# Ordering expert tiles by token group and spreading the final sum over the tile stage

**Profile.** The page is one execution under the profiler, slowest core; times in us unless marked ns, Lnnn a source line. Parts: engine busy times, 40 slices in busy tenths (PEclk is TensorE's granted clock), DMA queues, the critical chain, the costliest instruction groups (busy, mean ns, idle before and its releaser), DMA issues.

```text
span 414.7 us, 10289 instructions
## 1 busy us (share of the span) xinstructions
PE 315.8 (76%) x3281; PEld 236.1 (57%) x3281; DVE 256.7 (62%) x880; ACT 250.9 (61%) x589; POOL 211.6 (51%) x258
## 2 busy tenths in 40 slices
PE   5676998989898999989693700999999999991000
PEld 1353465748576666757472500899899899980000
DVE  2554377899989989898784282344444444440865
ACT  9253578787897978888765610466666666660000
POOL 8154234233584757577637672277677677673000
PEclk9799799999999999999986765799999999997555
DMA  6624555554656363647666856466666666623999
GB/s 201 216 58 112 112 108 119 116 109 86 138 142 162 112 178 77 165 87 187 145 175 178 212 195 252 120 183 170 180 180 188 174 170 189 169 60 77 397 399 344
DMA packets 76900, 68.89 MB, mean 166 GB/s; under 512 B 41002, under 2 KB 65967, under 8 KB 76720
## 3 DMA queue, kind: packets, MB, share of 16 engines
q1 hardware_dynamic: 65008, 43.76, 43.0%
q0 software_dynamic: 7296, 20.02, 13.2%
q10 hardware_dynamic: 4544, 4.46, 3.1%
HBM read 35.36 MB, written 30.62 MB: 159 GB/s over the span
## 4 chain that ended last, share of the span: by engine, by line
issue 22%; PE 20%; POOL 18%; DVE 12%; DMA 10%; ACT 8%; SPq 4%; DVEq 2%; POOLq 1%; ACTq 1%
POOL y_d L555 11%; POOL routed L516 4%; SPq L416 4%; DMA arena<-y_d 4%; PE bank L1239 2%; PE bank L1267 2%; PE bank L1303 2%; PE bank L1150 2%; DMA routed<-hrow,posi 2%; PE bank L1173 2%; PE bank L1252 2%; PE bank L1188 2%; DMA qT<-in_L_cond_weights,ids 1%; ACT cen L601 1%; ACT cen L592 1%
## 5 line engine op out<-in xcount | busy, mean ns | idle before, releaser
L555 POOL DMA_INDIRECT y_d<-cen,di x79 | 77.7, 983 | 47.2 <-issue 33.4
L516 POOL DMA_INDIRECT routed<-hrow,posi x64 | 64.4, 1007 | 17.9 <-issue 16.5
L1095 DVE SCALAR_TENSOR_TENSOR kT<-kT,hrow,bank 128x96 f32<-128x96 f32 x79 | 24.8, 314 | 71.0 <-ACT kT L775 71.0
L1409 PE MATMUL bank<-arena,qT 128*128 x316 | 66.6, 334 | 0.0
L497 POOL TENSOR_TENSOR sc<-sc,mx 128x512 f32<-128x512 f32 x28 | 29.5, 1052 | 44.5 <-DVE mx L900 44.2
L1409 PEld LDWEIGHTS bank<-arena,qT 128*128 128x128 f32 x316 | 51.1, 195 | 0.3 <-issue 0.2
L1419 PE MATMUL bank<-arena,sc 96*128 x158 | 47.3, 381 | 0.0
L1403 PE MATMUL bank<-ident,hrow 128*128 128x128 f32 x158 | 31.4, 281 | 18.6 <-DMA hrow<-routed 18.5
L780 ACT ACTIVATE cen<-bank 128x256 f32<-128x256 f32 x79 | 30.3, 384 | 23.6 <-PE bank L1419 23.5
L770 ACT ACTIVATE qT<-bank 128x256 f32<-128x256 f32 x79 | 29.9, 378 | 19.6 <-PE bank L1403 19.6
L1403 PEld LDWEIGHTS bank<-ident,hrow 128*128 128x128 f32 x158 | 22.6, 144 | 27.1 <-DMA hrow<-routed 19.1
(11 more groups left out here) (178 smaller groups left out, 697.8 us busy)
## 6 DMA issues: line engine op xcount, KB each, us to landing
hrow<-routed SPq DMA_DIRECT2D x79, 129.0 KB, 2.4
arena<-y_d SPq DMA_DIRECT2D x16, 512.0 KB, 12.4
v_d<-v_sb SPq DMA_DIRECT2D x8, 544.0 KB, 3.9
vx<-v_d SPq DMA_DIRECT2D x32, 136.0 KB
X<-in_x SPq DMA_DIRECT2D x8, 512.0 KB, 3.5
out_x<-X ACTq DMA_DIRECT2D x16, 256.0 KB, 8.5
arena<-kT SPq DMA_DIRECT2D x60, 64.0 KB
arena<-in_L_ffn_gate_w SPq DMA_DIRECT2D x4, 384.0 KB, 3.8
```

The costliest lines, as they stand in the source:

```text
L516: g_.indirect_dma_start(routed, bass.IndirectOffsetOnAxis(ap=posi[g % 2][:, t, k:k + 1], axis=0), hrow[:, g % 2, t, k, :], None).then_inc( ...
L555: g_.indirect_dma_start(y_d, bass.IndirectOffsetOnAxis(ap=di[:, n:n + 1], axis=0), ye[n], None, bounds_check=Y_ROWS - 1, oob_is_err=False) ...
L1095: v.scalar_tensor_tensor(out=hh[n % 2], in0=sg[n % 2], scalar=xe[n][:, D + 1:D + 2], in1=bank[2 + n % 2][:, F:2 * F], op0=ALU.mult, op1=AL ...
L1409: last = t_.matmul(bank[2 + n][:, 0:2 * F], xeT[n][:, c, :], gu[:, c, bass.ds(expert(k - 1), 1), :].rearrange("p o f -> p (o f)"), start=( ...
```

**Timings so far.**

| | us |
|---|---|
| time, median of 3 runs (lowest to highest) | 416.59 (415.45 to 418.47) |
| the profiled execution's own time | 416.47 |
| span of its profile | 414.7 |
| PE, DVE, ACT, POOL busy | 315.8, 256.7, 250.9, 211.6 |
| tile stage, first row load to the last store of rows landed | 256.4 to 378.8 |
| final sum | 378.8 to 414.7 |

**Computes.**

```
x = x + attn(cond(x, ids0, w1), wq, wk, wv, wp)
h = cond2(x, ids1, w2)                           # [128, 32, 256]
probs = softmax(h @ router_w)                    # 16 experts
weights, idx = top_k(probs, 2); weights /= sum(weights)
g = h @ gate_w[e];  u = h @ up_w[e]              # [256, 96] for each expert e
expert_out[e] = (silu(g) * u) @ down_w[e]        # [96, 256]
out = x + sum over the 2 chosen experts of weight * expert_out[e]
```

**Patch.** The counts of each group are kept, and the tiles are put in order of the group in which their first row was written, and within a group by expert. After group g is routed at most `begun_by(g)` tiles have begun, that is 8(g+1)+15, so the two pieces of the final sum of that group need only that many tiles stored. SyncE issues a piece's load 12 or 14 steps of its own tile loop after that count and its store 18 or 20 steps after; VectorE adds 9 and 10 (or 11 and 12) steps after it, one addition to a step. Stores of the output move from ScalarE's queue to SyncE's, and the 16 separate buffers of the final sum become 6. The tables are made from 128 cells (group by expert) with one tile on each partition instead of 79 by 16 elements on all partitions; a transpose and a matmul on TensorE bring them to one partition. Part of that work is moved ahead into the loop over groups.

```diff
+FIN_BUFS = 6
+CELLS = GROUPS * E
+FIN_LOAD = 12
+FIN_ADD = 9
+FIN_STORE = 18
...
-    filled = sb("filled", [P, E])
+    filled = sb("filled", [P, GROUPS + 1, E])
...
-    fin = [arena[:, i * FIN_WORDS:(i + 1) * FIN_WORDS].rearrange("p (t k d) -> p t k d", t=TF, k=TOPK) for i in range(FIN)]
+    fin = [arena[:, PAD_AT + i * FIN_WORDS:PAD_AT + (i + 1) * FIN_WORDS].rearrange("p (t k d) -> p t k d", t=TF, k=TOPK) for i in range(FIN_BUFS)]
...
+    def all_put(eng, n):
+
+        for j in range(DEEP):
+            eng.wait_ge(y_put[j], 16 * ((n - j + DEEP - 1) // DEEP))
+
+    def begun_by(g):
+
+        return (TOPK * GT * (g + 1) + E * (P - 1)) // P
+
+    def fin_at(q):
+
+        return begun_by(q * TF // TG)
...
-            def load_rows(k, j, i, row):
-                if isinstance(k, int) and k >= EXPERT_TILES:
-                    return
+            def load_row(k, row):
                 since(sp, hh_ok, k, DEEP)
-                sp.dma_start(xe[j], routed[bass.ds(row[j], P), :]).then_inc(xe_in[j], 16)
-
-            tiles(sp, load_rows, first_rows)
-
-            for j in range(DEEP):
-                sp.wait_ge(y_put[j], 16 * ((EXPERT_TILES - j + DEEP - 1) // DEEP))
-
-            for q in range(FIN):
-                sp.dma_start(fin[q], y_v[:, q * TF:(q + 1) * TF, :, :]).then_inc(fin_in[q], 16)
+                sp.dma_start(xe[k % DEEP], routed[bass.ds(row, P), :]).then_inc(xe_in[k % DEEP], 16)
+
+            def load_fin(q):
+
+                all_put(sp, fin_at(q))
+                if q >= FIN_BUFS:
+                    sp.wait_ge(fin_ok, q - FIN_BUFS + 1)
+                sp.dma_start(fin[q % FIN_BUFS], y_v[:, q * TF:(q + 1) * TF, :, :]).then_inc(fin_in[q], 16)
+
+            def store_out(q):
+
+                sp.wait_ge(fin_ok, q + 1)
+                sp.dma_start(out_v[:, q * TF:(q + 1) * TF, :], X[:, q * TF:(q + 1) * TF, :]).then_inc(out_put, 16)
+
+            rows = first_rows(0)
+            for i_ in range(2):
+                sp.wait_ge(scattered[i_], 16 * TOPK * TILES // 2)
+            sp.wait_ge(padded, 16)
+
+            for k in range(EXPERT_TILES + FIN_LOAD + FIN_STORE + 2):
+                if k < EXPERT_TILES:
+                    if k and k % DEEP == 0:
+                        rows = first_rows(k // DEEP)
+                    load_row(k, rows[k % DEEP])
+                for q in range(FIN):
+                    if k == fin_at(q) + FIN_LOAD + 2 * (q % (TG // TF)):
+                        load_fin(q)
+                    if k == fin_at(q) + FIN_STORE + 2 * (q % (TG // TF)):
+                        store_out(q)
...
+            def table_constants():
+
+                g_.iota(tile_no[:, :], [[1, EXPERT_TILES]], base=0, channel_multiplier=0, allow_small_or_imprecise_dtypes=True)
+                g_.iota(part_no[:, :], [[0, 1]], base=0, channel_multiplier=1, allow_small_or_imprecise_dtypes=True)
+                for i in range(2):
+                    g_.memset(cum[i][:, :, :], 0.0)
+                g_.memset(begun[:, 0, :], 0.0)
+                g_.memset(past[:, 0:1], 1.0)
+                for i in range(PACK):
+                    g_.memset(place_of[:, :, i:i + 1], float(E ** i))
+                for jumps, one in ((row_jump, float(PITCH)), (expert_jump, 1.0)):
+                    g_.memset(jumps[:, :, 1:E], one)
+                    g_.memset(jumps[:, 1:GROUPS, 0:1], (1 - E) * one)
+                    g_.memset(jumps[:, 0, 0:1], 0.0)
+                pool.drain()
+                g_.affine_select(out=place_of[:, :, :], in_=place_of[:, :, :], compare_op=ALU.is_equal, fill=0.0, base=0, pattern=[[-PACK, WORDS], [-1, PACK]],
+                                 channel_multiplier=1).then_inc(table_ok, 1)
...
+                if it == 3:
+                    table_constants()
...
-            for q in range(FIN):
-                act.wait_ge(fin_ok, q + 1)
-                act.dma_start(out_v[:, q * TF:(q + 1) * TF, :], X[:, q * TF:(q + 1) * TF, :]).then_inc(out_put, 16)
...
+            def count_tiles(g0, g1):
+
+                n = g1 - g0
+                new, old = begun[:, g0 + 1:g1 + 1, :], begun[:, g0:g1, :]
+                v.scalar_tensor_tensor(out=new, in0=filled[:, g0 + 1:g1 + 1, :], scalar=1.0 / P, in1=up[:, :].unsqueeze(1).to_broadcast([P, n, E]), op0=ALU.mult, op1=ALU.add)
+                dve.drain()
+                v.tensor_scalar(new, new, MAGIC, None, ALU.add)
+                dve.drain()
+                v.tensor_scalar(new, new, MAGIC, None, ALU.subtract)
+                dve.drain()
+                v.tensor_tensor(cum[0][:, g0:g1, E // 2:], new, old, ALU.subtract)
+                flat = begun[:, :, :].rearrange("p g e -> p (g e)")
+                jumps = jump[:, :, :].rearrange("p g e -> p (g e)")
+                v.tensor_tensor(jumps[:, g0 * E:g1 * E], flat[:, g0 * E:g1 * E], flat[:, (g0 + 1) * E - 1:(g1 + 1) * E - 1], ALU.subtract)
+                dve.drain()
+                v.scalar_tensor_tensor(out=jump[:, g0:g1, :], in0=jump[:, g0:g1, :], scalar=float(P), in1=row_jump[:, g0:g1, :], op0=ALU.mult, op1=ALU.add)
+                for i, step_ in enumerate((1, 2, 4)):
+                    v.tensor_tensor(cum[(i + 1) % 2][:, g0:g1, E // 2:], cum[i % 2][:, g0:g1, E // 2:], cum[i % 2][:, g0:g1, E // 2 - step_:E // 2 + E - step_], ALU.add)
+                    dve.drain()
+                for g in range(g0, g1):
+                    a, b = cum[1][:, g, E // 2:], cum[1][:, g, 0:E]
+                    if g == 0:
+                        v.tensor_tensor(ends[:, g, :], a, b, ALU.add)
+                    else:
+                        v.scalar_tensor_tensor(out=ends[:, g, :], in0=a, scalar=ends[:, g - 1, E - 1:E], in1=b, op0=ALU.add, op1=ALU.add)
+                    dve.drain()
+
+            def prepare_tables():
+
+                dve.wait_ge(table_ok, 1)
+                v.tensor_scalar(up[:, :], expert_no[:, :], -float(PITCH) / P, (P - 1) / 2 / P, ALU.mult, ALU.add)
+                with nc.allow_low_precision(reason="one whole number below 2**24 and zeros"):
+                    v.tensor_reduce(word_of[:, :], place_of[:, :, :], AX.X, ALU.add)
+                v.tensor_tensor(sel[:, :], eighth[:, :], expert_no[:, :], ALU.mult)
+                dve.drain()
+                v.tensor_reduce(pad_at[:, 2:3], sel[:, :], AX.X, ALU.add)
+                dve.drain()
+                v.scalar_tensor_tensor(out=pad_at[:, 0:1], in0=pad_at[:, 2:3], scalar=-float(P), in1=pad_at[:, 0:1], op0=ALU.mult, op1=ALU.add)
+
+            def number_pads():
+
+                dve.wait_ge(pad_ok, 1)
+                v.tensor_scalar(pad[:, :, D], pad_no[:, :], pad_at[:, 0:1], None, ALU.add)
+
+            def place_pads():
+
+                v.tensor_tensor(sel[:, :], eighth[:, :], filled[:, GROUPS, :], ALU.mult)
+                dve.drain()
+                v.tensor_reduce(pad_at[:, 1:2], sel[:, :], AX.X, ALU.add)
+                dve.drain()
+                v.tensor_tensor(pad_i[:, :], pad_at[:, 1:2], pad_at[:, 0:1], ALU.add).then_inc(padi_ok, 1)
+
+            def make_tables():
+
+                total = ends[:, GROUPS - 1, E - 1:E]
+                every_end = ends[:, :, :].rearrange("p g e -> p (g e)")
+                v.scalar_tensor_tensor(out=my_no[:, :], in0=part_no[:, :], scalar=total, in1=part_no[:, :], op0=ALU.is_lt, op1=ALU.mult)
+                v.tensor_scalar(live[:, :], tile_no[:, :], total, float(Y_ROWS), ALU.is_ge, ALU.mult)
+                dve.drain()
+                v.tensor_scalar(past[:, 1:CELLS], every_end[:, 0:CELLS - 1], my_no[:, :], None, ALU.is_le)
+                dve.drain()
+                v.tensor_tensor(passed_by[0][:, :], past[:, :], jump[:, :, :].rearrange("p g e -> p (g e)"), ALU.mult)
+                v.tensor_tensor(passed_by[1][:, :], past[:, :], expert_jump[:, :, :].rearrange("p g e -> p (g e)"), ALU.mult)
+                dve.drain()
+                v.tensor_reduce(my_row[:, :], passed_by[0][:, :], AX.X, ALU.add)
+                dve.drain()
+                v.scalar_tensor_tensor(out=my_row[:, :], in0=my_no[:, :], scalar=float(P), in1=my_row[:, :], op0=ALU.mult, op1=ALU.add).then_inc(my_row_ok, 1)
+                v.tensor_reduce(my_expert[:, :], passed_by[1][:, :], AX.X, ALU.add).then_inc(my_expert_ok, 1)
+                dve.wait_ge(row_ready, 1)
+                v.tensor_copy(first_row[:, :], ps_pt[0:1, 0:EXPERT_TILES]).then_inc(first_row_ok, 1)
+                dve.wait_ge(words_ready, 1)
+                v.tensor_copy(expert_of[:, :], ps_o[0:1, 0:WORDS]).then_inc(expert_ok, 1)
...
+                if it == GROUPS + 2:
+                    number_pads()
...
+                if it == GROUPS:
+                    prepare_tables()
...
                 step_o(it - 2)
+                if it == GROUPS + 1:
+                    count_tiles(0, GROUPS - 1)
                 norm_o(it - 1, 0)
...
```

(134 more changed lines are left out.)

**Forecast.** The prediction took the tile stage as bound by TensorE and the final sum after it by DMA. Its terms: 416.6 − 25 (tail) + 3 (late loads) + 1 (table work) = 395.6 us; it predicted 395.5 us, range 389 to 404.

**After the run.** Faster: a run takes 5.6% less time than it did.

| | before | after |
|---|---|---|
| time, median (lowest to highest), us | 416.58 (415.35 to 418.58), 10 runs | 393.57 (391.41 to 397.83), 10 runs |
| ratio | | 0.944 (95% interval 0.941 to 0.947) |
| span of the profile, us | 414.7 | 390.3 |
| first row load issued, us from the start | 256.44 | 254.51 |
| start of the last scatter of tile rows | 376.72 | 379.03 |

Times are medians of all executions; ratios, their intervals and comparisons leave out executions in a slower state, such as the one of 397.83 us here and one of 395.89 us further down.

What follows compares the result with a forecast made beforehand.

Steps and rivals of the forecast that it cites:

- The tail: After the last tile rows land: two load issues, a landing, two additions and a store, 10 to 11 us, removing about 25.
- DMA under the tiles: In the tile stage: fourteen pieces, 11 MB, take 30 us of all DMA engines against 33 us idle, a close fit.
- The additions in VectorE's idle time: In the tile stage: an addition of 0.69 us fits into VectorE's idle 0.78 us of each 1.41 us tile.
- Late loads: In the tile stage: a piece's load landing after some four tiles, 5.6 us, holds VectorE, then TensorE; 3 us charged.
- Tables: Before the first row load: smaller tables gain nothing; their work moved into the group loop costs about 1 us.
- The strongest way to end slower: In the tile stage: saturated DMA adds 0.6 us to each of 52 tiles, 31 us, about 424; slower by over 1%: 0.02.

**Why the prediction was right.**

The forecast was 395.5 us, between 389 and 404. The kernel took 393.57 us, 5.6% under the 416.58 of before.

**Main cause.** The final sum had been a stage of its own behind the last tile, bound by DMA. Twelve of its sixteen pieces are now loaded and added while TensorE works on tiles, and two more are added by 378.6 us, before the last scatter starts. From the start of the last scatter to the end of the span the kernel took 38.0 us and now takes 11.3. With the new order and the new tables but the final sum whole at the end again, the kernel took 416.07 us, against 391.91 for the changed one on the same chip: 24.2 us are the move alone.

**The tail, forecast at 10 to 11 us once the last rows have landed (25 us saved).** Measured: 9.2 us, from 381.09 to 390.3, so 26.7 saved. The terms named add up to 11.1, and the measured ones differ. The two issues of 512 KB loads were put at 1.86 us each, 3.7 in all, read off a row of the old queue of sixteen loads; now such an issue took 0.38 us in the median, and only the first load's landing, 3.6 us after its issue at 381.29 where 3 were assumed, lies ahead of the additions. Two additions of 0.69 us were counted, but both pieces wait for the last rows: four additions run from 384.88 to 387.71, 2.8 us. From there to the end, for the last store, it took 2.6 us, where 3 were assumed. That the sum comes within 2 us is partly luck: the issues were counted too high and the additions and the load too low, and the errors cancelled in part.

**DMA under the tiles, forecast to fit closely.** It fits. With the additions and stores two tiles later DMA moved 300 GB/s at a share of 0.93 between 300 and 340 us, TensorE was busy 40.00 of those 40 us, and the tile stage took 120.0 us, against 120.3 before the change. What the crowd costs is time to landing. Between 300 and 366 us the median row load of a tile took 2.4 us from issue to landing before and 5.1 now (4.5 in another execution). It is issued up to 8 tiles ahead, and TensorE has no wait for one in that stretch. The Trainium skill, page DMA: Bandwidth & Descriptors, section Queues, rings and completion order, states that on each DMA engine the descriptors of one ring are consumed in ring order; row loads and the pieces' loads are all issued by SyncE, and their longer landings here agree with that, though no run put them on different queues to show it. GpSimd's scatters, which SyncE does not issue, took longer too, 3.2 us in the median before and 4.9 now, but 3.3 in the other execution, so what part of the delay is the shared queue stays open.

**The additions in VectorE's idle time, forecast to fit.** They do: an addition took 0.69 us, and VectorE had 0.78 us of idle time a tile. With the additions two tiles later, twelve of the sixteen pieces were still added under the tiles, and the stage did not grow.

**Late loads, forecast at 3 us.** This was the right mechanism and near the right size. The room was put at four tiles, 5.6 us, from a load's issue to its first addition. For the first piece of each pair it was less: 4.3 to 4.7 us from the issue to the point at which VectorE stood ready, while these loads took 5.3 to 6.0 us. So each of the six waited, for 0.6 to 1.3 us. Earlier loads, the other way to give them room, were not tried. The stage grew by 4.2 us in the profiled execution, all of it in five scatters that came late behind an addition waiting for its load; in two others with the additions at the same place it grew by 2.5 and 4.7. Additions and stores two tiles later took these late scatters away, and by the ratios the time fell by some 2.6 to 4.5 us. Additions one tile earlier made it 12 us longer, 404.15 us, with 7.7 us more of waiting for loads and some 1.7 us from a granted clock that stood at half for 3.4 us. At the same traffic, the place of the additions decides what the stage loses.

**Tables, forecast as no gain, with 1 us lost in the loop over groups.** No gain, as the first row load waits for the scattered rows, both before and after. Order and tables alone made the kernel 0.4% slower, 1.6 us (interval 0.1 to 0.7%), so a small loss is real. Its place is not shown: with the moved table work put back behind the loop the kernel took 391.24 us, the same as 391.91 within the intervals. The profile after has the first row load 1.9 us earlier than before. That is not to be told from the spread between executions: in five profiles of kernels with the same instructions up to that point it was issued at 254.1, 254.5, 256.2, 256.7 and 260.8 us.

**The strongest way to end slower, 424 us by saturated DMA,** did not come: the DMA share between 300 and 340 us reached 0.92, and the tiles kept their pace but for the 4.2 us of late loads.

**What to carry to other kernels.**

A stage bound by DMA behind a stage bound by TensorE can go under it if the order of the work lets parts finish early. Here that was worth 24 us, and the ordering by itself nothing. Give each background load room for its landing time under load, not for that of an idle queue: an engine that waits in order for a late transfer holds everything behind it, and here two tiles more of room took the loss away with the traffic unchanged, while one tile less cost 12 us. An issue time read from a crowded queue is the queue's, not the instruction's.

**What was not expected of the hardware.**

- An issue of the same 512 KB load took 0.38 us in the median on SyncE when the pieces' loads came in ones and twos, and 1.83 to 3.03 us behind ten such loads issued since 379.3 us. These are the issues of before in the chain of waits:

```profile
384.81 3.03 SPq L416
387.88 1.86 SPq L416
...
391.69 1.83 SPq L416
```

- DMA at a share of 0.93 and 300 GB/s did not slow TensorE's stream by a measurable amount, at the full granted clock.
- The room for a load does not pay evenly: two tiles more gave 2.6 to 4.5 us, one tile less took 12. The stretches in which TensorE stood still grew with it, up to 1.91 us, and behind that one its granted clock was at half for 3.4 us.
